# Activation quantization: scaling and rounding from VectorE to ScalarE, in quarters

**Profiler page.** The page is one execution under the profiler, slowest core; times in us unless marked ns, Lnnn a source line. Parts: engine busy times, 40 slices in busy tenths (PEclk is TensorE's granted clock), DMA queues, the critical chain, the costliest instruction groups (busy, mean ns, idle before and its releaser), DMA issues.

```text
span 14868.8 us, 102528 instructions; the slowest of 8 cores (14802.9 to 14868.8 us)
## 1 busy us (share of the span) xinstructions
PE 7625.2 (51%) x30447; PEld 3269.5 (22%) x30860; DVE 6238.3 (42%) x7134; ACT 1470.8 (10%) x1680; POOL 615.5 (4%) x1028
## 2 busy tenths in 40 slices
PE   1103566566656566156566566656574454344534
PEld 0101222222222222122222222222221121111211
DVE  5634444444444442444444444444414323443233
ACT  0001111111111110101111111111100000000000
POOL 4620000000000000000000000000000000000000
PEclk9999888888878888578888888878767777677767
DMA  5540000000000002100000000000111122112221
GB/s 171 161 121 30 4 4 8 4 4 7 4 7 4 4 5 72 53 6 8 4 4 8 4 4 7 4 7 4 33 67 57 70 89 79 53 65 75 91 68 63
DMA packets 237087, 569.93 MB, mean 38 GB/s; under 512 B 41731, under 2 KB 115588, under 8 KB 219014
## 3 DMA queue, kind: packets, MB, share of 16 engines
q1 hardware_dynamic: 187398, 454.24, 9.5%
q0 software_dynamic: 49152, 109.12, 2.5%
HBM read 454.16 MB, written 109.05 MB: 38 GB/s over the span
## 4 chain that ended last, share of the span: by engine, by line
PE 46%; DVE 33%; issue 8%; DMA 6%; ACT 4%; DVEq 2%; ACTq 1%; SPq 1%; POOL 0%; POOLq 0%
PE P L693 6%; PE P L694 5%; PE P L695 5%; DVE t_El L174 4%; PE P L1165 3%; PE P L850 3%; PE P L1170 3%; DVE t_rc L174 3%; DVE t_qs L174 3%; ACT t_Ef L174 3%; PE P L852 2%; DVE t_Eh L174 2%; PE P L851 2%; DVE t_qr L174 2%; PE P L1293 2%
## 5 line engine op out<-in xcount | busy, mean ns | idle before, releaser
L693 PE MATMUL P<-t_xn2h,t_winh 128*64 128x512 bf16 x3072 | 1330.6, 433 | 1570.7 <-DVEq L175 1551.2
L174 DVE CAST t_Eh<-t_Ef 128x1024 bf16<-128x1024 f32 x1024 | 710.7, 694 | 2543.6 <-ACTq L175 2226.0
L850 PE MATMUL P<-t_Eh,t_vth 128*65 128x512 bf16 x2048 | 834.1, 407 | 946.8 <-DVEq L175 945.3
L694 PE MATMUL P<-t_xn2l,t_winh 128*64 128x512 bf16 x3072 | 1316.6, 429 | 0.0
L695 PE MATMUL P<-t_xn2h,t_winl 128*64 128x512 bf16 x3072 | 1299.7, 423 | 0.0
L174 DVE TENSOR_TENSOR t_El<-t_Ef,t_Eh 128x1024 bf16<-128x1024 f32 x1024 | 1254.3, 1225 | 80.1 <-issue 3.0
L174 ACT ACTIVATE t_Ef<-P 128x1024 f32<-128x1024 f32 x512 | 524.4, 1024 | 4300.6 <-PE P L826 4260.6
L693 PEld LDWEIGHTS P<-t_xn2h,t_winh 128*64 128x64 bf16 x3072 | 378.1, 123 | 2166.8 <-issue 1926.1
L852 PE MATMUL P<-t_El,t_vth 128*65 128x512 bf16 x2048 | 841.0, 411 | 0.0
L851 PE MATMUL P<-t_Eh,t_vtl 128*65 128x512 bf16 x2048 | 839.8, 410 | 0.0
L174 ACT ACT_TABLE_LOAD x80 | 102.6, 1283 | 6829.7 <-PE P L826 2795.2
(11 more groups left out here) (132 smaller groups left out, 9775.5 us busy)
## 6 DMA issues: line engine op xcount, KB each, us to landing
t_wgb<-wgT_s SPq DMA_DIRECT2D x64, 1024.0 KB, 5.2
t_wub<-wuT_s SPq DMA_DIRECT2D x64, 1024.0 KB, 7.8
t_wdb<-wdT_s SPq DMA_DIRECT2D x512, 128.0 KB, 2.1
t_wt<-wg SPq DMA_DIRECT2D x64, 512.0 KB, 4.4
t_wt<-wu SPq DMA_DIRECT2D x64, 512.0 KB, 4.4
t_wt<-wd SPq DMA_DIRECT2D x64, 512.0 KB, 4.1
t_Xt<-x SPq DMA_DIRECT2D x32, 512.0 KB, 3.5
xn_s<-t_xnt POOLq DMA_DIRECT2D x32, 512.0 KB, 2.9
```

What stands on the lines that cost most here:

```text
L174: _a(*args, **kw)
L693: tensor.matmul(ps, lh, rh, start=(c == 0), stop=False)
L694: tensor.matmul(ps, lh, rl, start=False, stop=False)
L850: tensor.matmul(P3[0:65, :], vh, eh, start=st, stop=False)
```

**Starting point.**

| | us |
|---|---|
| time, median of 2 runs | 15021.82 (14997.48 to 15046.17) |
| profiled execution: time | 14870.4 |
| profiled execution: span of its slowest core | 14868.8 |
| start of the second phase's first quantization | 11085.0 |
| busy in the span: VectorE / TensorE / ScalarE | 6238.3 / 7625.2 / 1470.8 |
| one stretch of hidden-tile quantization, 140 us (11280 to 11420): busy VectorE / TensorE / ScalarE | 107.88 / 16.19 / 0.00 |
| starts of three successive hidden-tile maxima | 12223.76, 12255.91, 12288.03 |

**Task.**

```python
def _act_quant(x):
    scale = 127.0 / jnp.clip(jnp.max(jnp.abs(x), axis=-1, keepdims=True), 1e-05)
    return jnp.clip(jnp.round(x * scale), -128.0, 127.0) / scale
def _bitlinear(x, w):
    return jnp.einsum('bsi,oi->bso', _act_quant(x), _weight_quant(w))
def ffn(x, w_gate, w_up, w_down):        # 1024 -> 4096 -> 1024
    gate = jax.nn.silu(_bitlinear(x, w_gate))
    up = _bitlinear(x, w_up)
    return _bitlinear(gate * up, w_down)
xn = _layernorm(x)
s = attention(xn)
out = x + s * silu(ffn(xn, w_gate, w_up, w_down))
```

**Patch.** For both quantizations, the scaling plus 512 and the cast to int32 become two ScalarE activations (`Copy` with bias and scale) that both read the source tile, one writing f32 and one int32. VectorE keeps the maximum, the scale, the subtraction, the comparison and the sum. The hidden tile is now done in four quarters of 1024 columns, in two alternating halves of `t_y` and `t_i32`, and the transposes and the copies out of PSUM follow each quarter. `sec` puts a section on an engine, `VV`, `AA` and `MM` count what VectorE, ScalarE and TensorE have finished.

```diff
--- before.py
+++ after.py
@@ -1073,10 +1073,8 @@
                         in_=xn_s[crow + 128 * tt:crow + 128 * tt + 128, :]), 16)
                 sec("sync", f_ldn)
 
-                def f_q(vector, tt=tt, par=par, ldt=LD.tok(), mmn=MM.n, cc=cc):
+                def f_qs(vector, tt=tt, par=par, ldt=LD.tok()):
                     LD.wait(vector, ldt)
-                    if cc > 0 or tt > 0:
-                        vector.wait_ge(MM.h, mmn)
                     xc = t_xnc[par][:]
                     cb = 8 * tt
                     vector.reduce_max(t_fq[:, cb:cb + 1], xc, AX,
@@ -1092,18 +1090,36 @@
                                                 OP.mult)
                     vector.tensor_mul(t_fq[:, cb + 3:cb + 4], t_fq[:, cb + 2:cb + 3],
                                       t_scal[:, 1:2])
-                    vector.tensor_mul(t_fq[:, cb + 4:cb + 5], t_fq[:, cb + 2:cb + 3],
-                                      t_scal[:, 3:4])
-                    vector.tensor_scalar(t_y[:, 0:1024], xc, t_fq[:, cb + 1:cb + 2],
-                                         512.0, OP.mult, OP.add)
-                    vector.tensor_copy(t_i32[:, 0:1024], t_y[:, 0:1024])
-                    vector.tensor_sub(t_y[:, 0:1024], t_y[:, 0:1024], t_i32[:, 0:1024])
-                    vector.tensor_single_scalar(t_c01[:, 0:1024], t_y[:, 0:1024],
+                    VV.inc(vector.tensor_mul(t_fq[:, cb + 4:cb + 5],
+                                             t_fq[:, cb + 2:cb + 3],
+                                             t_scal[:, 3:4]))
+                sec("vector", f_qs)
+
+                qs = 1024 * (tt % 2)
+                def f_qa(scalar, tt=tt, par=par, qs=qs, vvn=VV.n):
+                    scalar.wait_ge(VV.h, vvn)
+                    xc = t_xnc[par][:]
+                    cb = 8 * tt
+                    scalar.activation(t_y[:, qs:qs + 1024], xc, AF.Copy,
+                                      bias=512.0, scale=t_fq[:, cb + 1:cb + 2])
+                    AA.inc(scalar.activation(t_i32[:, qs:qs + 1024], xc, AF.Copy,
+                                             bias=512.0,
+                                             scale=t_fq[:, cb + 1:cb + 2]))
+                sec("scalar", f_qa)
+
+                def f_qr(vector, tt=tt, qs=qs, aan=AA.n, mmn=MM.n, cc=cc):
+                    vector.wait_ge(AA.h, aan)
+                    if cc > 0 or tt > 0:
+                        vector.wait_ge(MM.h, mmn)
+                    ys = t_y[:, qs:qs + 1024]
+                    i32s = t_i32[:, qs:qs + 1024]
+                    vector.tensor_sub(ys, ys, i32s)
+                    vector.tensor_single_scalar(t_c01[:, 0:1024], ys,
                                                 0.5, OP.is_gt)
-                    VV.inc(vector.scalar_tensor_tensor(t_xq[:], t_i32[:, 0:1024],
-                                                       -512.0,
-                                                       t_c01[:, 0:1024], OP.add, OP.add))
-                sec("vector", f_q)
+                    VV.inc(vector.scalar_tensor_tensor(t_xq[:], i32s, -512.0,
+                                                       t_c01[:, 0:1024],
+                                                       OP.add, OP.add))
+                sec("vector", f_qr)
                 if cc == 0 and tt == 0:
                     tap_dump("xq0", t_xq[:], [(VV, VV.n)])
 
@@ -1203,7 +1219,7 @@
                 tap_dump("h00", t_h[0][:], [(VV, VV.n)])
 
             for tt in range(4):
-                def f_hq(vector, tt=tt, mmn=MM.n, cc=cc, aan=AA.n):
+                def f_hqs(vector, tt=tt, mmn=MM.n, cc=cc, aan=AA.n):
                     cb = 8 * tt
                     if cc > 0:
                         vector.wait_ge(MM.h, mmn)
@@ -1220,43 +1236,55 @@
                     vector.tensor_single_scalar(t_fq[:, cb + 5:cb + 6],
                                                 t_fq[:, cb + 5:cb + 6], 1.0 / 127.0,
                                                 OP.mult)
-                    vector.tensor_mul(t_fq[:, cb + 7:cb + 8], t_fq[:, cb + 5:cb + 6],
-                                      t_scal[:, 5:6])
-                    for qq in range(2):
-                        hsl = t_h[tt][:, 2048 * qq:2048 * qq + 2048]
-                        vector.tensor_scalar(t_y[:], hsl, t_fq[:, cb + 6:cb + 7],
-                                             512.0, OP.mult, OP.add)
-                        vector.tensor_copy(t_i32[:], t_y[:])
-                        vector.tensor_sub(t_y[:], t_y[:], t_i32[:])
-                        for hh in range(2):
-                            ys = t_y[:, 1024 * hh:1024 * hh + 1024]
-                            vector.tensor_single_scalar(t_c01[:], ys, 0.5, OP.is_gt)
-                            ins = vector.scalar_tensor_tensor(
-                                t_hq[:, 2048 * qq + 1024 * hh:
-                                     2048 * qq + 1024 * hh + 1024],
-                                t_i32[:, 1024 * hh:1024 * hh + 1024],
-                                -512.0, t_c01[:], OP.add, OP.add)
-                    VV.inc(ins)
-                sec("vector", f_hq)
-                if cc == 0 and tt == 0:
-                    tap_dump("hq0", t_hq[:], [(VV, VV.n)])
-
-                for grp in range(4):
-                    def f_trh(tensor, tt=tt, grp=grp, vvn=VV.n):
+                    VV.inc(vector.tensor_mul(t_fq[:, cb + 7:cb + 8],
+                                             t_fq[:, cb + 5:cb + 6],
+                                             t_scal[:, 5:6]))
+                sec("vector", f_hqs)
+
+                r_t = {}
+                for qq in range(4):
+                    hs = 1024 * (qq % 2)
+                    def f_hqa(scalar, tt=tt, qq=qq, hs=hs, cb=8 * tt,
+                              vvn=r_t.get(qq - 2, 0) or VV.n):
+                        scalar.wait_ge(VV.h, vvn)
+                        hsl = t_h[tt][:, 1024 * qq:1024 * qq + 1024]
+                        scalar.activation(t_y[:, hs:hs + 1024], hsl, AF.Copy,
+                                          bias=512.0,
+                                          scale=t_fq[:, cb + 6:cb + 7])
+                        AA.inc(scalar.activation(t_i32[:, hs:hs + 1024], hsl,
+                                                 AF.Copy, bias=512.0,
+                                                 scale=t_fq[:, cb + 6:cb + 7]))
+                    sec("scalar", f_hqa)
+
+                    def f_hqr(vector, tt=tt, qq=qq, hs=hs, aan=AA.n):
+                        vector.wait_ge(AA.h, aan)
+                        ys = t_y[:, hs:hs + 1024]
+                        i32s = t_i32[:, hs:hs + 1024]
+                        vector.tensor_sub(ys, ys, i32s)
+                        vector.tensor_single_scalar(t_c01[:], ys, 0.5, OP.is_gt)
+                        VV.inc(vector.scalar_tensor_tensor(
+                            t_hq[:, 1024 * qq:1024 * qq + 1024], i32s,
+                            -512.0, t_c01[:], OP.add, OP.add))
+                    sec("vector", f_hqr)
+                    r_t[qq] = VV.n
+
+                    def f_trh(tensor, tt=tt, qq=qq, vvn=VV.n):
                         tensor.wait_ge(VV.h, vvn)
                         for c in range(8):
-                            ci = 8 * grp + c
+                            ci = 8 * qq + c
                             ins = tensor.transpose(P2b[:, 128 * c:128 * c + 128],
                                                    t_hq[:, 128 * ci:128 * ci + 128],
                                                    t_eyeb[:])
                         MM.inc(ins)
                     sec("tensor", f_trh)
 
-                    def f_evh(vector, tt=tt, grp=grp, mmn=MM.n):
+                    def f_evh(vector, tt=tt, qq=qq, mmn=MM.n):
                         vector.wait_ge(MM.h, mmn)
-                        dst = t_hqT[tt][:, 1024 * grp:1024 * grp + 1024]
+                        dst = t_hqT[tt][:, 1024 * qq:1024 * qq + 1024]
                         VV.inc(vector.tensor_copy(dst, P2b[:]))
                     sec("vector", f_evh)
+                if cc == 0 and tt == 0:
+                    tap_dump("hq0", t_hq[:], [(VV, VV.n)])
 
             vv_hqT = VV.n
             if cc + 1 < N_CC:
```

**Estimate beforehand.** The prediction took the chains of handovers between engines in the second phase as the bound. From 15022 us, -6 for hidden tiles, +26 for x tiles and +123 for table loads gave 15165 us, range 15000 to 15205.

**Effect.** Slower: a run takes 1.2% more time than it did.

The changed kernel took 15135.97 us (median of 22 runs, 14975.88 to 15301.77) against 14994.96 us before (21 runs, 14809.45 to 15111.08). The ratio is 1.0117, with a 95% interval from 1.0079 to 1.0156: 175 us more by the ratio (0.0117 x 14995; the interval is 118 to 234 us), 141 us by the medians. The profiled execution took 15056.47 us, with a span of 15054.9 us on its slowest core, core 4 (before: 14870.4 and 14868.8, core 2).

What follows compares the result with a forecast made beforehand.

Steps and rivals of the forecast that it cites:

- The wait that counts: Second phase, eight chunks of 512 tokens: the length of each chain of handovers sets the end, not VectorE's busy time.
- Loads by section: 160 added ScalarE blocks: each seems to load a table anew, 1283 ns; 96 exposed loads make 123 us.
- its strongest rival: Copy loads no table and activations are a little shorter: about 15030 us; no chance of its own given.
- The exposed second quarter: Hidden tile: the second activation pair, 2.1 us plus about 0.3 for handovers, is exposed, waiting for the first quarter's eviction.
- The sum: Whole kernel: 15022 - 6 (hidden tiles) + 26 (x tiles) + 123 (table loads) = 15165 us, 1% slower.
- +76 us for hidden tiles: 32 hidden tiles: 0.2 us gained per tile, 6 us in all, against 64 exposed table loads of 1283 ns.
- +67 for x tiles: 32 x tiles: 1.6 us saved and 2.4 us waited per tile, 26 us lost, and 32 exposed table loads.
- the 1056 of a Square from SBUF: ScalarE activations: sized by a 1024-wide activation from SBUF of 1056 ns, so a pair costs 2.1 us.
- The third and fourth quarter: Hidden tile: the last two activation pairs run behind VectorE and were put at nothing.
- The handovers: Between VectorE and ScalarE: about 0.3 us for the two handovers of an activation pair.

**Why the prediction was right.**

The main cause of the loss is that the ScalarE half of the first two quarters of each hidden tile, and of each x tile, stands in series with VectorE, and that every ScalarE section (one block of instructions handed to that engine) begins with a table load. The change added 160 sections and 160 loads of 1283 ns; 64 of them in hidden tiles and 32 in x tiles stand in a wait of VectorE, 96 x 1.283 = 123 us of the 173 us that the quantization stages grew by. With all ScalarE work of a chunk in one section, and nothing else altered, the loads fell from 240 to 89, the stages by 110 us, and the kernel from 1.0117 (1.0079 to 1.0156) to 1.0034 (0.999 to 1.0078) of the time before.

**The wait that counts (right).** The forecast held that the length of the chain of handovers sets the stage, not VectorE's busy time. VectorE's busy time fell by 197 us, and yet the quantization stages grew by 173: its subtractions now wait 96 times for ScalarE, 377 us in all.

**Loads by section (right).** It was read from 16 loads in 16 ScalarE sections of the second phase, where nothing but Silu ever ran. The changed kernel loads once for each section, although between the loads of a hidden tile only Copy runs. The Trainium skill, "ScalarE activation tables: per-element evaluation and per-set limits", section "Table sets in the compiler and the runtime", says that the compiler's back end places the loads per block; if a section is such a block, 240 loads against 89 with the sections merged agree. The Trainium skill, "ScalarE: Activation LUTs", section "Table sets: the hidden batching unit", says that copy is in every set and that calls are to be batched by set; by that alone the Copy sections would have needed no load, and the time would have been near 15030 us, where the forecast put its strongest rival. The trace does not agree with that reading: 160 sections of nothing but Copy brought 160 loads, so here calls have to be batched by section too.

**The exposed second quarter (right).** The forecast took two of four activation pairs per hidden tile as exposed, the second because its counter falls back to the copy of the first quarter out of PSUM. The trace shows 3.89 us of idle VectorE before each of two subtractions and 0.25 before the others. With that wait moved to the tile's scale, the loads still in place, the hidden stages fell by 116 us and the kernel came to 1.0013 (0.9968 to 1.0058) of the time before. This share and that of the loads overlap, since the second pair carries a load: 32 of the 96 exposed loads go with either edit.

**The sizes (terms too small).** The sum was +76 us for hidden tiles (-6 and 64 loads) and +67 for x tiles; the stages grew by 102.7 and 70.1. The loads were sized right, so the miss is elsewhere. An activation took 1148 ns, not the 1056 of a Square from SBUF. Four exposed in each hidden tile, that is 0.37 us a tile and 12 us in all, and for the x tiles 6 us. The third and fourth quarter, which the sum put at nothing, still leave VectorE idle for 0.25 us each, 16.7 us in all. The two account for the 27 us that the sum was short for hidden tiles, to within 2 us. The handovers were sized right: without a load VectorE waited 2.62 us per pair, two activations of 1.15 and 0.3 beside them, as in the sum. For x tiles the sum was 3 us short and not 6, since on core 2 VectorE also waited 2.6 us less for the transfers that bring the x tiles (`t_xnc`; 120.6 us before, 118.0 after).

The Trainium skill, "ScalarE: Activation LUTs", section "What ACT_TABLE_LOAD costs", gives some 93 ns for each pointer operand of one value per partition. The scale here is such an operand and that of the Square is not, and 1148 - 1056 = 92 ns agrees; no run varied the operand alone.

The forecast of 15165 us stands 29 us above the median, nearer than its terms deserve, and that is luck: by the ratio the loss is 175 us where the sum had 143, and the forecast started from 15022 us, the median of two runs, 27 us above the median of all 21.

**What the change could have gained.** With one ScalarE section per chunk and the second quarter waiting only for the scale, a hidden tile takes 30.40 us against 32.12, 44 us less over the eight stages. An x tile still loses, since its single activation pair has nothing to run behind: 25 us over seven stages and 7 in the first x quantization. These nearly cancel, and the time can't be told from that before (1.0025, 0.9979 to 1.007).

**What to carry to other kernels.**

Before work is moved to an idle engine, write down the first piece of each tile: if it waits for a value that the other engine has only just computed, as the scale here, that piece is in series, and only the later ones can run behind the other engine; such a tile with one piece gained nothing here. Count the code sections that the move adds on ScalarE, not only the activation functions: here each section began with its own 1.28 us load, and one section for many tiles took 151 of the 160 away. Where a wait value comes from a lookup with a fallback, check what the fallback waits for; here one such value cost 116 us.

**What the runs showed of the hardware.**

A repeated table load cost what its row shows and no more: with it a wait of VectorE was 3.89 us, without it 2.62, 1.27 us apart at a row of 1283 ns. The Trainium skill, "ScalarE: Activation LUTs", section "What ACT_TABLE_LOAD costs", adds a drain of about 1380 ns to each switch to another set. For the reloads between two Copy sections of this kernel no such time appears in the wait; no row names the set that is loaded.

An f32 subtraction of VectorE on 128x1024 values took 1224 to 1227 ns in all 160 cases, with an activation running on ScalarE beside it or without.
